# The beginning reordered: maxima of ln_g and ln_b, folding of the biases, and the first projection in two parts

## The diff under test

The two maxima of `ln_g` and `ln_b` move ahead of and between VectorE's maxima of the weights. `query_moments` and `query_affine` of tiles 0, 1 and 2 take other places among the folds and the low parts: on VectorE tile 1's affine stands behind the second half's folds, and tile 2's moments and affine stand behind all low parts. ScalarE normalises tile 1 ahead of the second half's high parts. TensorE projects tile 0's first half ahead of the last four turns of weights, and each half waits for one chunk of `wl` at a time. The choice of the routed matrix, and the steps that prepare it, move back by some instructions or one tile.

```diff
--- before.py
+++ after.py
@@ -748,7 +748,7 @@
                     pool.tensor_tensor(w_g[:, h, :], w_raw[:, h, :], g_bc, ALU.mult).then_inc(w_gain, 1)
                     if h == H - 3:
                         query_low(0, 0)
-                        query_sum_rows(0, 0)
+                query_sum_rows(0, 0)
                 query_low(1, 1)
                 pool.wait_ge(w_bias, H)
                 query_sum_rows(1, 1)
@@ -762,8 +762,8 @@
                         query_sum_rows(i + 2, k)
                     else:
                         key_low(i + 2 - QT)
-                    if 3 <= i < 3 + CH:
-                        routed_minus_last((i - 3,))
+                    if 4 <= i < 4 + CH:
+                        routed_minus_last((i - 4,))
                     if 13 <= i < 13 + CH:
                         routed_low((i - 13,))
                 over_tiles(0, QT - 1, query_step)
@@ -841,9 +841,15 @@
                     wait(pe, q_qcl, 2 * i + half - 3)
                     if half == 1:
                         wait(pe, q_hat1, i - 1)
-                    if i == 0:
-                        pe.wait_ge(wt_lo, 4 * half + 4)
                     project(Q_PR[(2 * k + half) % 4], xTh[:, k], xTl[:, k], P, half).then_inc(q_proj, 1)
+
+                def first_query_proj(half):
+                    pe.wait_ge(q_th[0], query_turned(0))
+                    at = slice(half * HW, half * HW + HW)
+                    for c in range(CH):
+                        pe.wait_ge(wt_lo, half * CH + c + 1)
+                        last = split_product(Q_PR[half], P, xTh[:, 0, c, :], xTl[:, 0, c, :], wh[:, c, at], wl[:, c, at], c == 0, c == CH - 1)
+                    last.then_inc(q_proj, 1)
 
                 def query_turn_hat(i, k, half):
 
@@ -979,9 +985,9 @@
                         last = nc.tensor.transpose(ZT[0:3 * FR, at:at + P], zf[:, s].rearrange("p c b k -> p (c b k)"), ident[:, :])
                     last.then_inc(z_t, 1)
 
-                def turn_weights(half, chunks):
-
-                    for k in range(HH):
+                def turn_weights(half, chunks, heads=range(HH)):
+
+                    for k in heads:
                         if CH - 1 in chunks:
                             pe.wait_ge(w_bias, half * HH + k + 1)
                         pe.wait_ge(w_sub, half * HH + k + 1)
@@ -1019,15 +1025,17 @@
 
                 pe.wait_ge(ident_ready, 2)
                 pe.wait_ge(const_ready, 1)
+                turn_weights(0, range(CH - 1), (0, 1))
                 turn_tops(w_bound, MAX, col(WMAXP), TOPS)
-                turn_weights(0, range(CH - 1))
+                turn_weights(0, range(CH - 1), (2,))
                 spread_top(w_bound, TOP_THERE, cf[0:1, WTOP:WTOP + 1], TOP)
+                turn_weights(0, range(CH - 1), (3,))
                 turn_weights(0, (CH - 1,))
                 turn_weights(1, range(CH - 1))
+                first_query_proj(0)
                 pe.wait_ge(w_power, 1)
                 turn_weights(1, (CH - 1,))
-                query_proj(0, 0, 0)
-                query_proj(0, 0, 1)
+                first_query_proj(1)
 
                 def query_step(i, k):
                     if i == 0:
@@ -1375,30 +1383,27 @@
                     act.wait_ge(w_neg, h + 1)
                     nc.scalar.activation(w_g[:, h, 0:DIM - 1], w_g[:, h, 0:DIM - 1], ACT.Identity, bias=last_col[:, h:h + 1]).then_inc(w_sub, 1)
 
-                less_last(0)
-                less_last(1)
+                for h in range(HH - 1):
+                    less_last(h)
                 query_deviation(0, 0)
-                less_last(2)
+                less_last(HH - 1)
                 query_normalise(0, 0)
                 query_high(0, 0)
-                less_last(3)
-                less_last(4)
+                less_last(HH)
                 act.wait_ge(w_power, 4)
                 for n in range(CH - 1):
                     weights_high(n)
-                less_last(5)
+                for h in range(HH + 1, H):
+                    less_last(h)
+                weights_high(CH - 1)
                 query_deviation(1, 1)
-                weights_high(CH - 1)
-                less_last(6)
                 query_normalise(1, 1)
                 query_high(1, 1)
-                less_last(7)
+                for n in range(CH, 2 * CH):
+                    weights_high(n)
                 query_deviation(2, 0)
-                for n in range(CH, 2 * CH - 1):
-                    weights_high(n)
                 query_normalise(2, 0)
                 query_high(2, 0)
-                weights_high(2 * CH - 1)
 
                 def query_step(i, k):
                     if i == 0:
@@ -1726,39 +1731,36 @@
                                            op0=ALU.mult, op1=ALU.add, accum_out=w_g[:, h, DIM - 1:DIM]).then_inc(w_bias, 1)
                     dve.wait_ge(w_bias, h + 1)
 
+                dve.wait_ge(ld_g, 16)
+                link(v.tensor_reduce(cf[0:1, GMAX:GMAX + 1], g_bc[0:1, :], AX.X, ALU.max, apply_absolute_value=True))
                 for n in range(WP2):
                     dve.wait_ge(ld_w[n], 16)
                     last = v.tensor_reduce(w_top[:, n:n + 1], w_raw[:, 2 * n:2 * n + 2, :], AX.XY, ALU.max, apply_absolute_value=True)
-                    if n == 1:
-                        query_moments(0, 0)
+                    if n == 0:
+                        dve.wait_ge(ld_b, 16)
+                        link(v.tensor_reduce(cf[0:1, BMAX:BMAX + 1], b_bc[0:1, :], AX.X, ALU.max, apply_absolute_value=True))
+                        link(v.tensor_scalar(cf[0:1, BMAX:BMAX + 1], cf[0:1, BMAX:BMAX + 1], DIM / XB / 2.0, None, ALU.mult))
                 link(last)
                 v.tensor_reduce(col(WMAXP), w_top, AX.X, ALU.max).then_inc(w_bound, 1)
-                query_affine(0, 0)
-                dve.wait_ge(ld_g, 16)
-                dve.wait_ge(ld_b, 16)
-                link(v.tensor_reduce(cf[0:1, GMAX:GMAX + 1], g_bc[0:1, :], AX.X, ALU.max, apply_absolute_value=True))
-                link(v.tensor_reduce(cf[0:1, BMAX:BMAX + 1], b_bc[0:1, :], AX.X, ALU.max, apply_absolute_value=True))
-                link(v.tensor_scalar(cf[0:1, BMAX:BMAX + 1], cf[0:1, BMAX:BMAX + 1], DIM / XB / 2.0, None, ALU.mult))
                 link(v.tensor_tensor(cf[0:1, GMAX:GMAX + 1], cf[0:1, GMAX:GMAX + 1], cf[0:1, BMAX:BMAX + 1], ALU.max))
+                query_moments(0, 0)
                 dve.wait_ge(w_bound, TURNED_TOPS)
                 link(v.tensor_reduce(cf[0:1, TMP:TMP + 1], TOPS, AX.X, ALU.max))
                 v.tensor_tensor(cf[0:1, WTOP:WTOP + 1], cf[0:1, GMAX:GMAX + 1], cf[0:1, TMP:TMP + 1], ALU.mult).then_inc(w_bound, 1)
-                fold_bias(0)
+                query_affine(0, 0)
                 dve.wait_ge(w_bound, TOP_SPREAD)
                 power_of_two(v, chain(dve, w_power), col(WMAX), col(WP), col(WS), 1.0, TOP)
-                for h in range(1, HH):
+                for h in range(HH):
                     fold_bias(h)
-                query_moments(1, 1)
                 for n in range(CH):
                     weights_low(n)
-                    if n == 1:
-                        query_affine(1, 1)
-                query_moments(2, 0)
+                query_moments(1, 1)
                 for h in range(HH, H):
                     fold_bias(h)
-                query_affine(2, 0)
+                query_affine(1, 1)
                 for n in range(CH, 2 * CH):
                     weights_low(n)
+                query_moments(2, 0)
 
                 alpha = chain(dve, w_alpha)
                 alpha(v.tensor_scalar(col(INV_A), col(WP), 1.0 / XS, None, ALU.mult))
@@ -1766,17 +1768,18 @@
                 alpha(v.tensor_scalar(col(C_NUM), col(INV_A2), 1.0 / (D - 1), None, ALU.mult))
                 v.tensor_scalar(col(C_DENK), col(C_NUM), 0.5, None, ALU.mult)
                 alpha(v.tensor_scalar(col(C_DENQ), col(C_NUM), 0.5 / QR_SCALE, None, ALU.mult))
-                dve.wait_ge(route_act, 4)
-                link(v.tensor_scalar(r_sc, r_sc, r_ls, None, ALU.subtract))
-                link(v.tensor_tensor(r_sc, r_sc, r_g, ALU.subtract))
-                link(v.max(r_top, r_sc))
-                v.max_index(r_idx, r_top, r_sc).then_inc(route_idx, 1)
+
+                def route_index():
+                    dve.wait_ge(route_act, 4)
+                    link(v.tensor_scalar(r_sc, r_sc, r_ls, None, ALU.subtract))
+                    link(v.tensor_tensor(r_sc, r_sc, r_g, ALU.subtract))
+                    link(v.max(r_top, r_sc))
+                    v.max_index(r_idx, r_top, r_sc).then_inc(route_idx, 1)
 
                 def query_step(i, k):
                     if has(i - 1):
                         query_sum_squares(i - 1, 1 - k)
-                    if i > 0:
-                        either(query_affine, key_affine, i + 2, k)
+                    either(query_affine, key_affine, i + 2, k)
                     if has(i - 2):
```

(10 more changed lines are left out.)

## The program it belongs to

```python
x = x + xattn(layernorm(x), ctx, ctx)   # x: 32 x 100 x 512, ctx: 32 x 722 x 512
x = x + layernorm(x) @ W[idx] + b[idx]  # idx = argmax(log_softmax(logits) + gumbel(u))

# inside xattn, 8 heads of 128 columns:
def proj(t):
    return (layer_norm(t) * ln_g + ln_b) @ w_in.T     # w_in: 1024 x 512
f_q, f_k, f_v = proj(q), proj(k), proj(v)
# cosine similarity, ratios of variances and a decorrelation term are mixed,
# the mix is applied to f_v and goes through w_out
```

## The kernel as it stood

| what | value |
|---|---|
| time, median of 3 | 1663.47 us (1662.07 to 1663.56) |
| the profiled execution: its time, its span | 1661.31 us, 1659.6 us |
| TensorE busy | 1619.2 us, 98% of the span |
| VectorE, ScalarE, GpSimd busy | 81%, 74%, 69% |
| chain that ended last | TensorE 91%, VectorE 3% |
| mean granted TensorE clock | 0.999 |

### Its profile

One profiled execution on the slowest core, in us unless ns is written; L12 is line 12 of the kernel. 1 busy time (PEld: TensorE's weight loads), 2 busy tenths in 40 slices (PEclk: granted clock), 3 DMA queues, 4 the chain that ended last, 5 costly groups with the idle time before them and its releaser, 6 DMA issues.

```text
span 1659.6 us, 38675 instructions
## 1 busy us (share of the span) xinstructions
PE 1619.2 (98%) x11031; PEld 905.4 (55%) x11031; DVE 1349.1 (81%) x5383; ACT 1220.0 (74%) x3492; POOL 1140.6 (69%) x3048
## 2 busy tenths in 40 slices
PE   4998999999999999999999999999999999999998
PEld 2665545555555555555555555555555565544443
DVE  7997888898888888988888888888889888744454
ACT  5787767787888888888888888888888888522222
POOL 5777757877787777877877777778777777522221
PEclk9999999999999999999999999999999999999999
DMA  5432323333333333333333333334333332033333
GB/s 171 106 77 64 77 58 78 77 81 78 79 85 78 81 82 83 81 81 79 85 81 84 78 83 84 80 78 87 81 80 85 78 84 68 21 105 103 96 96 83
DMA packets 292068, 137.48 MB, mean 83 GB/s; under 512 B 255522, under 2 KB 256445, under 8 KB 291856
## 3 DMA queue, kind: packets, MB, share of 16 engines
q1 hardware_dynamic: 288108, 128.19, 34.2%
q10 hardware_dynamic: 3748, 6.82, 1.2%
HBM read 67.16 MB, written 6.55 MB: 44 GB/s over the span
## 4 chain that ended last, share of the span: by engine, by line
PE 91%; DVE 3%; POOL 2%; DMA 1%; ACT 1%; issue 1%; SPq 1%; POOLq 0%; ACTq 0%; DVEq 0%
PE bank L234 23%; PE bank L235 23%; PE bank L236 23%; PE bank L918 5%; PE bank L920 5%; PE bank L934 2%; PE bank L854 2%; PE bank L964 1%; PE bank L971 1%; PE bank L965 1%; DMA scratch<-scratch 1%; PE bank L1118 1%; PE bank L947 1%; PE bank L949 1%; PE bank L948 1%
## 5 line engine op out<-in xcount | busy, mean ns | idle before, releaser
L234 PE MATMUL bank<-wh,scratch 128*128 128x512 f16 (+1 forms) x1656 | 629.5, 380 | 3.6 <-DVE scratch L1624 2.3
L235 PE MATMUL bank<-wl,scratch 128*128 128x512 f16 (+1 forms) x1656 | 629.2, 380 | 0.0
L236 PE MATMUL bank<-wh,scratch 128*128 128x512 f16 (+1 forms) x1656 | 628.9, 380 | 0.0
L1274 ACT ACTIVATE scratch<-bank,rc 128x128 f16<-128x128 f32 (+2 forms) x1456 | 395.1, 382 | 67.1 <-DVE rc L1616 44.6
L1624 DVE SCALAR_TENSOR_TENSOR scratch<-bank,rc,scratch 128x128 f16<-128x128 f32 (+2 forms) x1456 | 389.5, 341 | 41.3 <-ACT scratch L1274 41.3
L248 DVE BATCH_NORM_STATS2 hb<-bank 128x6 f32<-128x128 f32 (+1 forms) x1656 | 345.7, 276 | 13.1 <-PE bank L236 10.3
L236 PEld LDWEIGHTS bank<-wh,scratch 128*128 128x128 f16 (+1 forms) x1656 | 165.4, 100 | 193.5 <-issue 2.0
L234 PEld LDWEIGHTS bank<-wh,scratch 128*128 128x128 f16 (+1 forms) x1656 | 165.3, 100 | 158.4 <-DMA scratch<-scratch 6.0
L235 PEld LDWEIGHTS bank<-wl,scratch 128*128 128x128 f16 (+1 forms) x1656 | 165.4, 100 | 152.4 <-issue 2.1
L654 POOL TENSOR_TENSOR scratch<-xh,scratch 128x512 f16<-128x512 f32 (+1 forms) x182 | 210.2, 1155 | 19.7 <-ACT scratch L1250 19.7
L918 PE MATMUL bank<-scratch 128*128 128x132 f16 (+3 forms) x1616 | 204.5, 220 | 2.6 <-POOL scratch L676 2.1
(11 more groups left out here) (277 smaller groups left out, 2759.9 us busy)
## 6 DMA issues: line engine op xcount, KB each, us to landing
scratch<-in_ctx_dram SPq DMA_DIRECT2D x181, 256.0 KB, 2.9
scratch<-in_x_dram SPq DMA_DIRECT2D x50, 256.0 KB, 3.0
scratch<-scratch SPq DMA_TRANSPOSE x462, 2.4
out_dram<-scratch ACTq DMA_DIRECT2D x25, 256.0 KB, 2.4
qu<-in_L_xattn_w_in_dram SPq DMA_DIRECT2D x4, 512.0 KB, 7.6
qu<-in_L_xattn_w_out_dram SPq DMA_DIRECT2D x1, 2048.0 KB, 11.5
qu<-in_L_ffn_W_dram SPq DMA_DIRECT2D x1, 1024.0 KB
scratch<-scratch SPq DMA_DIRECT2D x24, 32.0 KB, 1.9
```

The lines of the kernel that those rows point to most:

```text
L234: nc.tensor.matmul(bank[0:n, :], hi, w_hi, start=start, stop=False, skip_group_check=True)
L235: nc.tensor.matmul(bank[0:n, :], hi, w_lo, start=False, stop=False, skip_group_check=True)
L236: return nc.tensor.matmul(bank[0:n, :], lo, w_hi, start=False, stop=stop, skip_group_check=True)
L1274: last = nc.scalar.activation(kh[0:n, k, h, 2:RC], bank[0:n, n_h * D:n_h * D + D], ACT.Copy, scale=rc[0:n, k, h:h + 1])
```

## Expected

VectorE's chain to tile 0's transposes was taken to bound TensorE's start. Terms +1.3 - 0.9 - 0.85 moved the sum of squares (40.27 us) about -0.4 us; forecast 1663.0 us, range 1660.2 to 1666.2 us.

## Timing with the edit

The edit hardly moved the run time (+0.15%).

| what | before | after |
|---|---|---|
| time, median of 18 each, on the same chips | 1663.98 us | 1666.07 us |
| ratio after to before | | 1.0015, 95% interval 1.0009 to 1.0022 |
| span of the profiled execution | 1659.6 us | 1663.3 us |
| first projection of tile 0 begins | 31.36 us | 24.78 us |
| transposes of tile 0's normalised result | 42.23 us | 42.10 us |

The change makes the kernel slower by 0.15%, about 2.5 us. TensorE's busy time is the same in both profiles (1619.2 and 1619.4 us); it does not tell which part of the work ran at half speed, nor where that part held others up.

The account below looks back on a forecast made before the run.

Parts of the forecast that it names:

- What bounds the beginning: TensorE's start: VectorE's chain sets tile 0's transposes at 42.23 us; an earlier first projection is worth nothing unless it moves.
- The two maxima against the new wait: VectorE: maxima and a scalar step, about 1.5 us, leave; about 2 us wait enters; low parts end near 34.3 us.
- The choice of the routed matrix: VectorE's chain: this choice fills the 0.64 us first-projection wait and 0.29 us ScalarE wait, or these go; -0.9 us.
- The saving foreseen elsewhere: VectorE at 34.45 us: a tiny product that took 1.01 us while GpSimd ran may take 0.15 us; -0.85 us.
- TensorE's longer wait: TensorE ahead of tile 0's transposes: first products come some us earlier, then it waits longer; no cost in the sum.
- the strongest way to slower: TensorE idles 3 to 4 us before the transposes, clock falls, 2.6 us; about 1667 us; slower by over 0.2%: 0.08.

## Afterwards

### Why the prediction missed

The forecast was 1663.0 us, no change that counts, with VectorE's chain 0.4 us earlier. Measured were 1666.07 us, a ratio of 1.0015 (1.0009 to 1.0022): slower, by little, and inside the range that was given.

- **What bounds the beginning: right in one half.** The forecast said that the transposes of tile 0's normalised result, held by VectorE's chain, mark when TensorE can run on, and that an earlier first projection is worth nothing by itself. The projection moved 6.6 us earlier (31.36 to 24.78 us) and the transposes 0.13 us (42.23 to 42.10 us). With the new first projection alone added to the kernel before, the ratio was 1.0002. But within the whole change its place is not worth nothing: with it put back and all else left in, the transposes stood at the same distance from the turns of the weights (20.14 and 20.15 us), and the ratio was 1.0001 (0.9992 to 1.0010). The early projection gains nothing there and costs the loss.
- **The two maxima against the new wait: right in the number, in part by luck.** About 1.5 us was to leave the chain and a wait of 2 us for ScalarE to come in, so that the second half's low parts end near 34.3 us. The wait was 2.12 us and they ended at 34.33 us. The forecast's own terms add up to an earlier end: 31.40 - 1.5 - 1.3 (tile 2's moments and affine, which went behind) + 2 + 2.95 is 33.55 us. The end came as said because only 0.7 us of the 1.5 us reached this wait. With tile 1's moments and affine moved earlier the wait vanished and the kernel took 0.9995 of the time before (0.9986 to 1.0004), 0.2% less than the whole change.
- **The choice of the routed matrix: mis-sized.** It was to fill two waits of 0.64 and 0.29 us and to add nothing of its own; it took 2.0 us, from 38.68 to 40.68 us, where it had taken 0.8 us before. The saving foreseen elsewhere, a 1.01 us product that would shrink when GpSimd is idle, did come (0.16 us), but the collision only changed its victim: the subtraction of eight numbers took 1.18 us while GpSimd ran an addition of 128x512 from 39.02 to 40.28 us. The sum of squares came 0.41 us late, not 0.4 us early. About 0.5 us was won back behind it, where ScalarE's standard deviation was already there. The Trainium skill, SBUF — State Buffer, section "SBUF: two separate sides", says that VectorE with two inputs in SBUF and a GpSimd instruction that reads SBUF take turns at a shared pair of ports, each holding it for a whole instruction; the trace agrees: the subtraction starts at 39.12 us and ends at 40.30 us, with GpSimd's addition.
- **TensorE's longer wait, priced at nothing: the step that failed.** The forecast said that TensorE "waits longer for the same transposes", and put this wait into the sum at no cost. It named the fall of the clock as the strongest way to slower, and gave slower by over 0.2% a chance of 0.08. The fall happened, at a lower price than it was given there (2.6 us for the clock alone). Behind the 2.58 us gap the granted clock went to 0.50, the low level, until about 46.4 us, and tile 1's second half took 4.28 us and not 2.62 us. Tile 2's first projection started 1.50 us late.

**The main cause** is this fall of the clock on the path. With twelve matmuls whose result nobody needs in front of the transposes, and all else of the change left in, the clock stayed up there, the stretch between first and second transposes shrank from 4.77 to 3.22 us, and the ratio was 0.9999 (0.9990 to 1.0008), where the change has 1.0015. The change opened the gap because it sped up TensorE's side of the beginning and not VectorE's, whose saving went into a wait for ScalarE that the same change had made. The distance from the turns of the weights to tile 2's first projection goes with the ratios: 25.82 us in the change (1.0015), 24.28 us with the gap filled (0.9999) and with the first projection put back (1.0001), 23.45 us with tile 1's affine earlier (0.9995), and 25.56 us with only the gap ahead of it filled (1.0006). With the choice of the matrix later it was 23.09 us, but this lead was lost in a wait of 2.64 us at 55.77 us (1.0020).

The Trainium skill, TensorE: Matmul & The Clock Gate, section "What's actually happening", says that the array's clock has two levels, 1.2 and 2.4 GHz, by how busy it has lately been, and that the observation does not start with the kernel, so that the moment of a change varies. The traces agree: matmuls stand 0.43 or 0.22 us apart and nothing between for long, and gaps of nearly one length end either way.

What stays open: why the clock stayed up in the profiles of two kernels with gaps of 2.37 us (first projection put back) and 2.61 us (first projection alone) before the transposes. Both lack the other gap of the change, 3.08 us ahead of tile 0's second half, but with that gap filled (and the other grown to 4.26 us) the clock fell all the same. One profile each does not tell a rule from chance.

Nor is all of the loss explained. In the two profiles the kernel after is 1.5 us behind from tile 2 to about 190 us, 0.9 us behind at 268 us (at the seam near 235 us the clock fell in the profile before and not in the one after), 2.1 us behind at 341 us, 2.9 us at 1442 us and 3.7 us at the end. Part of this later loss stands in waits for transposing transfers (1.06 and not 0.74 us at 313.24 us, 2.98 and not 2.47 us at 1471.6 us), without a fall of the clock; the medians differ by 2.1 us only, so some of it is the chance of one execution. The 18 executions of the change form two groups: nine with mean granted clocks of 0.997 or 0.998 took 1663.3 to 1665.6 us, among them the profiled one, and nine with 0.996 or less took 1666.6 to 1670.0 us. So further falls in the slower nine are likely. No profile shows one of them. And a lower mean clock does not always cost as much: of 33 executions of the kernel before, the seven at 0.993 to 0.995 had a median of 1662.9 us and the others 1662.5 us.

### What to carry to other kernels

Ahead of making one engine's work earlier, follow the chain that releases it next: if that does not move, the gain turns into idle time, and on TensorE a gap of 2.58 us here cost 1.5 us of half-speed matmuls behind it. If the gap cannot be closed, work that nobody needs, put into it, can be cheaper than the gap, as it was here. The place counts: put into the 3.08 us gap earlier on, twelve such matmuls only let TensorE wait 4.26 us instead of 2.58 us for the transposes, and the clock fell there. When a step is moved on a second engine, look at who is queued behind it on the third: here one small affine behind four folds held up four large high parts.

### What the runs showed of the hardware

- Near the beginning TensorE's clock fell in or behind idle gaps of 2.58, 3.08 and 4.26 us and stayed up behind gaps of 1.12, 1.50, 2.37, 2.61 and 2.64 us. At about 235 us every kernel has a gap of 2.28 to 2.52 us at the seam to the context tiles: in six of the eight profiles the clock fell there (2.28 to 2.39 us, the kernel before with 2.33 us among them), in that of the kernel after (2.52 us) and in that with the choice of the matrix later (2.30 us) it did not. Near 1470 us it stayed up behind a gap of 3.03 us in two profiles. The length of a gap alone does not decide.
- The clock can fall without a gap: with the choice of the matrix later it fell near 396 us, behind 96 matmuls of one column each and with no idle time of 0.1 us or more in the 10 us before, and the same matmuls then took 6.01 us and not 4.32 us.
- The view by windows gives a granted clock of 1.00 for 30 to 35 us of the kernel before, where the matmuls stood 0.43 us apart, as at the low level. Ahead of its first change the column cannot be trusted; the distance of the starts can.
- A VectorE subtraction of eight numbers of one partition took 0.15 us with GpSimd idle (kernel before, at 36.19 us) and 1.18 us beside GpSimd's addition of 128x512 (kernel after, at 39.12 us). A product of two single numbers took 0.17 to 1.05 us, and ended with a GpSimd multiplication each time.
